# Spline functions of a KAN layer one at a time, through three PSUM banks

### What does this kernel compute?

```python
def b_splines(x, grid, k):          # k = 3, grid of 12 equally spaced knots
    x = x[..., None]
    bases = ((x >= grid[:-1]) & (x < grid[1:])).astype(x.dtype)
    for j in range(1, k + 1):
        left = (x - grid[:-(j + 1)]) / (grid[j:-1] - grid[:-(j + 1)])
        right = (grid[j + 1:] - x) / (grid[j + 1:] - grid[1:-j])
        bases = left * bases[..., :-1] + right * bases[..., 1:]
    return bases                    # 8 functions of each feature

def kan_layer(x, grid, w_base, w_spline):
    base = jax.nn.silu(x) @ w_base.T
    bases = b_splines(x, grid, K)
    spline = jnp.einsum('nig,oig->no', bases, w_spline)
    return base + spline
...
h = kan_layer(xf, grid, w1_base, w1_spline)      # 128 -> 512
out = kan_layer(h, grid, w2_base, w2_spline)     # 512 -> 128
```

### What was edited?

All eight functions of a job are made in one way. GpSimd clamps the features around the function's middle knot, in one of four buffers. ScalarE takes the distance into one of three PSUM banks and then two squares of it into the arena. VectorE makes the outer cube (in the arena), the inner cube (in the bank) and their difference, which is the function. The orders of issue are: on ScalarE `distance(f)` and then `squares(f - 1)`; on VectorE `inner_cube(f)`, `outer_cube(f + 1)`, `spline(f)`. Copies and normalization steps are put at other places between the functions, and some loops of GpSimd, ScalarE and VectorE wait for their sources explicitly or are unrolled.

```diff
+        def bank(f):
+            return ps[:, (5, 4, 7)[f % 3], :]
...
 GpSimd
             def job(n, src):
-                for h in range(2):
-                    at = 2 * n + h
-                    pool.wait_ge(s_dist, GB * (at + 1))
-                    if not isinstance(n, int) or n > 0:
-                        pool.wait_ge(s_inner, GB * (at - 1))
-                        pool.wait_ge(s_peak, GB * (at - 1))
-                    nc.gpsimd.tensor_scalar(neg[:, h], dist, kn[:, 1:2], kn[:, 7:8], ALU.min, ALU.add).then_inc(s_neg, 1)
-                    for j in range(GB):
-                        knot = HALF * h + 2 * j + 3
-                        nc.gpsimd.tensor_scalar(near[:, h, j, :], src, high[:, knot:knot + 1], low[:, knot:knot + 1],
-                                                ALU.min, ALU.max).then_inc(s_near, 1)
-                    pool.wait_ge(s_nsq, at + 1)
-                    nc.gpsimd.tensor_tensor(cube[:, h], cube[:, h], neg[:, h], ALU.mult).then_inc(s_cube, 1)
+                for j in range(NBAS):
+                    f = NBAS * n + j
+                    if f >= 4:
+                        pool.wait_ge(s_dist, f - 3)
+                    nc.gpsimd.tensor_scalar(near[:, f % 4, :], src, high[:, j + 2:j + 3], low[:, j + 2:j + 3],
+                                            ALU.min, ALU.max).then_inc(s_near, 1)
...
 ScalarE (distances, outer_square and function_pair go)
+            def distance(f):
+                if f >= 3:
+                    act.wait_ge(s_bas, f - 2)
+                elif f == 1:
+                    act.wait_ge(s_sv, NC)
+                elif f == 2:
+                    act.wait_ge(s_ln[1]["done"], 2)
+                act.wait_ge(s_near, f + 1)
+                knot = f % NBAS + 2
+                nc.scalar.activation(bank(f), near[:, f % 4, :], ACT.Abs, bias=neg_knots[:, knot:knot + 1])\
+                    .then_inc(s_dist, 1)
+            def squares(f):
+                act.wait_ge(s_dist, f + 1)
+                nc.scalar.activation(outer[:, f % 4, :], bank(f), ACT.Square, bias=kn[:, 7:8]).then_inc(s_square, 1)
+                nc.scalar.activation(inner[:, f % 4, :], bank(f), ACT.Square, bias=kn[:, 7:8], scale=2.0)\
+                    .then_inc(s_square, 1)
...
             def job(n, src, early=(), mid=(), end=()):
...
+                for j in range(NBAS):
+                    f = NBAS * n + j
+                    distance(f)
+                    if f > 0:
+                        squares(f - 1)
+                    if j == 0:
+                        for step in early:
+                            step()
+                    if j == 3:
+                        for step in mid:
+                            step()
+                        if n > 0:
+                            silu(n, src)
+                for step in end:
+                    step()
...
 VectorE (the body of job before goes)
+            def outer_cube(f):
+                dve.wait_ge(s_square, 2 * (f + 1))
+                nc.vector.scalar_tensor_tensor(outer[:, f % 4, :], bank(f), kn[:, 1:2], outer[:, f % 4, :],
+                                               ALU.subtract, ALU.mult).then_inc(s_cube, 1)
+            def inner_cube(f):
+                nc.vector.scalar_tensor_tensor(bank(f), bank(f), kn[:, 0:1], inner[:, f % 4, :], ALU.subtract, ALU.mult)\
+                    .then_inc(s_cube, 1)
+            def spline(f):
+                dve.wait_ge(s_cube, 2 * (f + 1))
+                o = slot(f // NBAS, f % NBAS + 1)
+                nc.vector.scalar_tensor_tensor(o, bank(f), 0.0, outer[:, f % 4, :], ALU.min, ALU.subtract)\
+                    .then_inc(s_bas, 1)
             def job(n, mid=(), end=()):
...
+                for j in range(NBAS):
+                    f = NBAS * n + j
+                    if f == 0:
+                        outer_cube(f)
+                    inner_cube(f)
+                    if f + 1 < NBAS * TILES:
+                        outer_cube(f + 1)
+                    spline(f)
+                    if j == 3:
+                        for step in mid:
+                            step()
+                for step in end:
+                    step()
```

More of the change, by code:

```diff
@@ L177, in build @@
         used[0] += 2 * CH
[L179 to L184, removed]
+        used[0] += 2 * CH
+        near = take(4, CH)
+        outer = take(4, CH)
+        inner = take(4, CH)
+        used[0] += 8 * CH
         late_xc = take(2, CH)
@@ L223, in build @@
                   "l1_residual", "t2_ready"))
-        s_dist, s_neg, s_nsq, s_cube, s_psq, s_inner, s_near, s_peak, s_ssq, s_prod = map(
-            sem, ("p_distances", "p_clamped", "p_outer_squares", "p_outer_cubes", "p_inner_squares", "p_inner_cubes",
-                  "s_features_clamped", "s_distances", "s_squares", "s_cubes"))
+        s_near, s_dist, s_square, s_cube = map(sem, ("features_clamped", "distances", "squares", "cubes"))
         s_bas, s_th, s_silu, s_used, s_h0ps, s_h3, s_o3, s_gen = map(
@@ L243, in out_bank @@
             return ps[:, 0 if isinstance(c, int) and c == NC - 1 else 6, :]
-        P_BANK, S_BANK = 5, (7, 4)
+        def bank(f):
+            return ps[:, (5, 4, 7)[f % 3], :]
         def hidden_features(m):
@@ L433, in _ @@
             with pool.If(pool.value_load(uneven[0:1, 0:1], min_val=0, max_val=1) == 0):
+                pool.wait_ge(s_ln[1]["done"], 1)
                 job(0, chunk(xn, 0))
+                pool.wait_ge(s_ln[1]["done"], 2)
                 job(1, chunk(xn, 1))
@@ L438, in _ @@
                     if 2 < c <= NC:
+                        pool.wait_ge(s_ln[1]["done"], c)
                         job(hidden_tile(c - 1), chunk(xn, c - 1))
                     for m in range(MT):
+                        pool.wait_ge(s_h3, MT * (c - 2) + (m + 1 if c == 2 else MT))
                         job(output_tile(c - 2) + m, h_sb[:, m, :])
@@ L611, in last_squares @@
                 ln_square(act, 1, 3)
[L613 to L647, removed]
@@ L715, in tiles @@
                 act.wait_ge(s_ln[1]["done"], 1)
-                job(0, chunk(xn, 0), early=(last_relus,), end=(last_squares,))
+                if per == 1:
+                    job(0, chunk(xn, 0), early=(last_relus,), end=(last_squares,))
+                else:
+                    job(0, chunk(xn, 0), early=(last_relus,), mid=(last_squares,))
                 act.wait_ge(s_ln[1]["done"], 2)
-                job(1, chunk(xn, 1), mid=(lambda: ln_sd(act, 1, 2, 2), lambda: silu(0, chunk(xn, 0))), end=(lambda: copy(0),))
+                first = (lambda: ln_sd(act, 1, 2, 2), lambda: silu(0, chunk(xn, 0)))
+                if per == 1:
+                    job(1, chunk(xn, 1), mid=first, end=(lambda: copy(0),))
+                else:
+                    job(1, chunk(xn, 1), early=first, mid=(lambda: copy(0),))
                 for m in range(MT):
                     act.wait_ge(s_h3, m + 1)
-                    job(output_tile(0) + m, hidden_features(m), end=(lambda: copy(m + 1),) if m < MT - 1 else ())
+                    job(output_tile(0) + m, hidden_features(m), mid=(lambda: copy(m + 1),) if m < MT - 1 else ())
                 act.wait_ge(s_ln[1]["done"], NC)
@@ L732, in tiles @@
                         if c < NC - 1:
-                            job(hidden_tile(c + 1), chunk(xn, c + 1))
-                        h_out(c)
+                            job(hidden_tile(c + 1), chunk(xn, c + 1), mid=(lambda: h_out(c),))
+                        else:
+                            h_out(c)
                         act.wait_ge(s_h3, MT * c + MT)
@@ L738, in _ @@
             with act.If(act.value_load(uneven[0:1, 0:1], min_val=0, max_val=1) == 0):
-                tiles(job, s_near, 2 * GB)
-                function_pair(TILES - 1, 1, 0)
-                function_pair(TILES - 1, 1, 1)
+                tiles(job, s_near, NBAS)
+                squares(NBAS * TILES - 1)
             with act.Else():
@@ L1321, in slot @@
                 return ring[:, bass.ds(n % RING, 1), k, :].rearrange("p o n -> p (o n)")
-            def job(n, mid=(), end=()):
[L1325 to L1350, removed]
@@ L1356, in late_h_jobs @@
                 add_out(c - 1)
-                with dve.Fori(2, MT) as k:
+                for k in range(2, MT):
                     job(output_tile(c) + k)
@@ L1449, in _ @@
                 job(output_tile(0) + 3)
-                with dve.Fori(2, NC) as c:
+                for c in range(2, NC):
                     job(hidden_tile(c))
```

### Where does the old version spend its time?

One profiled execution on the slowest core, in us unless ns is written; L12 is line 12 of the kernel. 1 busy time (PEld: TensorE's weight loads), 2 busy tenths in 40 slices (PEclk: granted clock), 3 DMA queues, 4 the chain that ended last, 5 costly groups with the idle time before them and its releaser, 6 DMA issues.

```text
span 548.9 us, 4428 instructions
## 1 busy us (share of the span) xinstructions
PE 420.8 (77%) x1036; PEld 194.1 (35%) x1036; DVE 380.4 (69%) x649; ACT 379.6 (69%) x634; POOL 338.3 (62%) x206
## 2 busy tenths in 40 slices
PE   3999976989947864309999999992994399565665
PEld 3234563655813322104444444430441143221221
DVE  4999968533366657777655777777677776777775
ACT  2572365263558868888558787878878888888772
POOL 9000020223287688788837888888797877887960
PEclk9999978997888895858999999999898599878877
DMA  9300000000000000000000000000000000000000
GB/s 321 167 2 0 0 0 2 0 0 1 0 0 2 0 0 1 0 0 1 1 0 1 0 0 21 1 1 0 0 0 1 19 0 0 0 0 1 20 0 20
DMA packets 3206, 7.98 MB, mean 15 GB/s; under 512 B 368, under 2 KB 2672, under 8 KB 2928
## 3 DMA queue, kind: packets, MB, share of 16 engines
q1 hardware_dynamic: 2608, 7.08, 3.3%
q10 hardware_dynamic: 576, 0.66, 0.5%
HBM read 6.69 MB, written 1.05 MB: 14 GB/s over the span
## 4 chain that ended last, share of the span: by engine, by line
PE 42%; ACT 22%; DVE 16%; issue 10%; POOL 8%; DMA 1%; DVEq 1%; ACTq 0%; SPq 0%; POOLq 0%
PE ps L1004 12%; PE ps L1047 12%; POOL arena L421 6%; ACT ps L639 6%; DVE ps L1336 6%; ACT arena L645 5%; ACT arena L646 5%; DVE arena L1343 5%; PE ps L807 4%; PE ps L789 3%; ACT ps L642 2%; PE ps L918 2%; PE ps L818 1%; DMA x<-in_x 1%; ACT arena L619 1%
## 5 line engine op out<-in xcount | busy, mean ns | idle before, releaser
L421 POOL TENSOR_SCALAR arena<-arena,kn 128x1024 f32<-128x1024 f32 x40 | 151.0, 3775 | 73.8 <-ACT arena L619 73.8
L1047 PE MATMUL ps<-arena,w 128*128 128x512 f32 (+1 forms) x288 | 144.6, 657 | 49.9 <-DVE arena L1343 33.9
L1004 PE MATMUL ps<-arena,w 128*128 (+1 forms) x216 | 97.4, 613 | 29.8 <-ACT arena L708 22.6
L1330 DVE SCALAR_TENSOR_TENSOR ps<-arena,kn,ps 128x512 f32<-128x512 f32 x80 | 60.4, 756 | 73.8 <-ACT ps L642 73.8
L1047 PEld LDWEIGHTS ps<-arena,w 128*128 128x128 f32 x288 | 57.6, 207 | 136.6 <-issue 87.0
L427 POOL TENSOR_TENSOR arena<-arena 128x1024 f32<-128x1024 f32 x40 | 94.1, 2352 | 0.0
L1334 DVE SCALAR_TENSOR_TENSOR arena<-ps,kn,arena 128x512 f32<-128x512 f32 x80 | 60.1, 751 | 34.1 <-ACT arena L646 34.1
L639 ACT ACTIVATE ps<-arena,neg_knots 128x512 f32<-128x512 f32 x80 | 55.0, 687 | 28.9 <-DVE arena L1343 28.9
L624 ACT ACTIVATE arena<-arena 128x1024 f32<-128x1024 f32 x40 | 42.3, 1057 | 45.8 <-POOL arena L421 45.8
L1004 PEld LDWEIGHTS ps<-arena,w 128*128 128x128 f32 x216 | 42.4, 197 | 84.6 <-issue 60.9
L1336 DVE SCALAR_TENSOR_TENSOR ps<-ps,kn,arena 128x512 f32<-128x512 f32 x80 | 60.0, 750 | 0.0
(11 more groups left out here) (177 smaller groups left out, 445.7 us busy)
## 6 DMA issues: line engine op xcount, KB each, us to landing
w<-in_w SPq DMA_DIRECT2D x2, 2304.0 KB, 13.5
x<-in_x SPq DMA_DIRECT2D x4, 256.0 KB, 5.8
out<-t SPq DMA_DIRECT2D x4, 256.0 KB, 2.2
arena<-in_wa ACTq DMA_DIRECT2D x1, 288.0 KB, 4.9
arena<-in_wb SPq DMA_DIRECT2D x1, 256.0 KB, 6.6
consts<-in_consts ACTq DMA_DIRECT2D x1, 192.0 KB, 3.9
arena<-in_consts ACTq DMA_DIRECT2D x1, 136.0 KB, 5.9
vecs<-in_vecs ACTq DMA_DIRECT2D x1, 28.0 KB, 5.2
```

The lines of the kernel that those rows point to most:

```text
L421: nc.gpsimd.tensor_scalar(neg[:, h], dist, kn[:, 1:2], kn[:, 7:8], ALU.min, ALU.add).then_inc(s_neg, 1)
L1004: ins = nc.tensor.matmul(ps[:, m, :], w1[:, k, m * P:(m + 1) * P], operand(n, k), start=(k == 0), stop=(k == SLOTS - 1))
L1047: ins = nc.tensor.matmul(out_bank(c), w2[:, m, k, :], operand(n0 + m, k), start=(m == 0 and k == 0), stop=(m == MT - 1 and k == SLOTS - 1))
L1330: nc.vector.scalar_tensor_tensor(ps[:, P_BANK, :], neg[:, h, j, :], kn[:, 0:1], ps[:, P_BANK, :], ALU.add, ALU.mult).then_inc(s_inner, 1)
```

### What were the times without the change?

| | before |
|---|---|
| median of 3 runs | 549.75 us (549.41 to 550.75) |
| the profiled execution: its time, and its span | 550.69 us, 548.9 us |
| busy: TensorE | 420.8 us, 77% of the span |
| busy: VectorE | 380.4 us, 69% |
| busy: ScalarE | 379.6 us, 69% |
| busy: GpSimd | 338.3 us, 62% |
| mean granted clock of TensorE | 0.882 of full speed |
| start of the last distance taken by L639 | 538.84 us of the span |
| chain that ended last | PE 42%, ACT 22%, DVE 16%, issue 10%, POOL 8% |

### What was expected?

It took one ScalarE-VectorE chain, walked once per function at 3.29 us, to set the pace: 549.75 us before, plus 161 us of laps, minus 18 us taken back, gives 693 us, range 678 to 708; slower 0.96.

### Faster or slower?

The kernel now needs 26.1% more time.

The kernel with the change took 693.77 us (692.69 to 694.22, four runs) against 549.74 us before: 1.2613 times as long, 95% interval 1.2591 to 1.2635. The profiled execution's span went from 548.9 to 691.6 us.

The account below looks back on a forecast made before the run.

Parts of the forecast that it names:

- The size of the lap: ScalarE-VectorE loop: distance, squares, outer cube, spline and signals, walked once per function, sum to 3.29 us a function.
- 161 us of laps: Spline loop: 160 x 3.29 = 526 us against 80 x 4.56 = 365 us before, so +161 us.
- 18 us back: Waits for GpSimd, copies and normalization, 20 us before: mostly swallowed by the new loop's idle time, taking back 18 us.
- The idle time of ScalarE: ScalarE in the new loop: 3.29 - 1.77 = 1.5 us idle per function, swallowing most of the 20 us.
- The other side: Banks let ScalarE run ahead; VectorE alone bounds at 2.02 us a function, about 508 us; faster given 0.03.
- TensorE get more idle time and not bound the end: TensorE: gets more idle time after the change and does not bound the end; no size given.
- half of the clamping go from GpSimd: GpSimd, which had slack: the change removes half of its clamping and all of its cubing; no time given.

### Why was the prediction right?

The forecast was 693 us, 678 to 708, slower; the kernel took 693.77 us against 549.74 us.

**The cause.** With the change a single chain through ScalarE and VectorE is walked once for each of the 160 spline functions. ScalarE issues distance(f+2), which waits for spline(f-1) to free its bank, ahead of squares(f+1), which wait for nothing new; VectorE issues outer_cube(f+1), which waits for those squares, ahead of spline(f), which could be stored. Each engine thus holds back what the other needs, behind an instruction that itself waits for the other. The lap takes 3.29 us for one function, where 4.56 us made two before. Two runs show that with this work and these three banks it is the order of issue: with the same instructions, and the squares issued right behind their distance, the kernel took 498.5 us; with the spline stored ahead of the next outer cube it took 519.1 us. Both kept the other moves of the change, the copies and normalization at other places and the altered loops, so those did not make it slower either.

**It was not the work.** VectorE's busy time did rise by 53.6 us, from 380.4 to 434.0, but it stood idle for 202 us before its outer cubes. With the inner cube left out, 107 us less of VectorE's work, the kernel still took 691.8 us. With one square of 0.57 us left out of the chain, on an engine with 1.42 us of idle time a lap, it took 601.5 us, 92 us less. The Trainium skill, in Perfetto Trace Analysis, section Identifying the Most-Contended Engine, advises to find the engine with the highest occupancy and to optimize it first. Here the traces do not bear that out: VectorE was the busiest of the three elementwise engines (TensorE's matmuls were busy for 65% of the span, but the page judges TensorE by its share of the peak arithmetic and by its weight loads, here 29%), and a quarter of its busy time taken away changed the time by 0.3%.

**Order and banks together.** Three banks are enough for 1.92 us a function once the squares are issued at once, so no more of them were needed. But the order costs this much only with three: with a fourth bank distance(f+2) would wait for spline(f-2), the chain of 3.29 us would then move two functions, 1.65 us each, and VectorE's own three steps, 1.93 us, would set the pace. That is an estimate from the lap; no run tried it, and the kernel's other five banks hold the hidden features and the output. The Trainium skill, in Perfetto Trace Analysis, section Optimization Strategy, says that the same gap repeating on an engine that should be saturated can mean too little SBUF or PSUM for the next tile. The gap repeats here, 1.42 us on ScalarE in each lap. With the squares issued at once and the banks as they were, ScalarE's waits for the stored function fell from 195 us in all to 11, so too few banks is not the only reading; that more banks would remove it too is not shown.

**The size of the lap.** The forecast added the steps and signals on the chain, as the kernel before showed them, to 3.29 us. The trace after has distance 0.62, first square 0.57, second square to its end 0.68, signal 0.03, outer cube 0.67, store 0.68, signal 0.04, again 3.29 us (449.65 to 452.94), and none of the seven is more than 0.01 us from the forecast's. The sum holds because the instructions are of the same kinds and sizes as before and ScalarE's and VectorE's did not change their speed.

**The count and what was given back.** These two terms were rougher than their total. The forecast added 161 us of laps and took 18 us back, a net of 143; the spans differ by 142.7. In the traces the laps between the first and the last wait for a bank add 153.0 us, not 161: the first three distances find a bank free, so there are 156 laps and not 160, and 79 of before and not 80. The idle time of ScalarE (1.42 us a lap, where the forecast had 1.5) did swallow other waits, but 15.3 us of them and not 18, and 5.1 us were added at the two ends. The errors of the terms cancelled, so that the total came out within 1 us of the measured time is luck; the 18 us were a round number near the 19.7 us of other waits of before, with no trace behind the share. That the loop's idle time hides such waits is borne out by the two runs with an order changed, where both engines or VectorE have none to spare: there 26 us of the same stretch are something other than laps, against 4.4 us with the change as it is.

**The other side.** The strongest opposite case was that the banks let ScalarE run ahead, with VectorE's three steps as the bound at 2.02 us a function and about 508 us in all. It did not happen with this order of issue. It is what happens with either engine's order changed: 2.05 us and 519.1 us, or 1.92 us and 498.5 us. VectorE's bound was 0.10 us too high: it counted the store by its duration, 0.68 us, where the next step starts 0.60 us after it, and the outer and the inner cube take 0.66 each: 1.92 us in all.

**TensorE and GpSimd.** The forecast had TensorE get more idle time and not bound the end. It has the same 1036 matmuls, its idle time grew from 128 to 239 us, and the loop is explained without it. In the last microseconds the forecast missed: the six last matmuls ran on end for 5.70 us, and the final addition started 2.48 us after the last stored function, against 1.48 before, as told below. The forecast also had half of the clamping go from GpSimd. The count did not fall, it clamps for 160 functions as before; but clamps of 0.76 us for one function replace those of 3.78 us for two, so that clamping fell from 211 to 122 us. Nothing in the time hangs on it.

### What carries over to other kernels?

When two engines pass work back and forth, write down for each the order in which it issues its steps and which step each waits for, then follow the chain until it comes back to the same step with a higher index: the pace is the time of that lap divided by the number of items that the index has moved. Buffers do not make engines run ahead if an instruction that waits for the newest result of the other engine stands in front of one that the other engine is waiting for; put the step that has all its inputs first. How old the awaited result may be is set by the number of buffers, so count the index over both: here three banks and this order make a lap of one function. Idle time on both engines with each naming the other as its releaser, a constant gap in every lap, is how this looks in a profile, and then only steps on the lap are worth shortening.

### What did the runs show of the hardware?

An instruction that waits holds the ones behind it on its engine, even when those have all their inputs: after the change the distance that started at 446.36 had ended at 447.05, but its squares did not start until 450.27, behind the next distance, which waited until 449.65 for its bank. The Trainium skill, in Trainium Architecture — The Big Picture, section Inside one NeuronCore, says that each engine has an instruction stream of its own and that the engines synchronize only through semaphores. The trace agrees: in the lap the distance and the outer cube start 0.04 and 0.03 us after the end of the other engine's instruction that they wait for.

What had not been reckoned with is TensorE's clock at the end. The lines of the last matmuls, of before and then of after (start, duration):

```profile
543.42 1.98 PE L1047 MATMUL ps<-arena,w 128*128 128x512 f32 x4 [1.00 <-DVE arena L1343]
```

```profile
682.46 5.70 PE L1037 MATMUL ps<-arena,w 128*128 128x512 f32 x6 [1.22 <-DVE arena L1326]
```

That is 0.50 us a matmul before and 0.95 us after. The granted clock was 1.00 from 543.4 to 545.4 us before and 0.50 from 682.4 to 688.2 us after: the last matmuls of after ran at the lower level of 1.2 GHz, those of before at 2.4 GHz. Ahead of them, from 675 to 682 us, TensorE was busy for 3.20 of 7.00 us, at a mean granted clock of 0.74. From the end of the last stored function to the last addition it took 1.48 us before and 2.48 us after. In the two runs with an order changed, where the last two matmuls took 1.13 us together, it took 1.22 us. That microsecond or so is all that the lower clock can be seen to cost; no run isolated it.

Left open: whether the outer cube could start behind the first square alone. It would read the bank while ScalarE's second square still reads it; no run has it. The Trainium skill, in PSUM — Partial Sum Buffer, section PSUM bank collisions raise a hardware error, says that two engines on the same 32 partitions of one bank at once raise an error, reads against reads included; no run here shows it.
